# Taking the maximum over two key chunks from one tile and the positive part of a difference tile

**Profile.** How to read it: one execution, slowest core, us unless ns; L and a number is a source line. 1 busy time by engine, 2 the same in 40 slices (tenths; PEclk the granted TensorE clock), 3 DMA queues, 4 the chain that set the end, 5 groups by cost and what they waited for, 6 DMA issues and landing times. The chain is left out here.

```text
span 2693.1 us, 40170 instructions
## 1 busy us (share of the span) xinstructions
PE 2297.7 (85%) x14544; PEld 1027.6 (38%) x14544; DVE 1897.4 (70%) x3935; ACT 1412.1 (52%) x2105; POOL 352.5 (13%) x559
## 2 busy tenths in 40 slices
PE   4799999999997469999985997699999968979896
PEld 2333333333332133333333443333333333644473
DVE  4788898889882568888853554688888458437644
ACT  1066677677775105667761222147677623853582
POOL 2000000000000010000120000100001214313430
PEclk8599999999999658999986998589999778989898
DMA  4310100000000150111230001501212224613460
GB/s 174 59 25 7 27 7 11 7 12 7 8 2 4 51 110 7 28 34 29 36 47 2 1 0 60 102 7 27 38 29 33 47 72 153 194 54 117 161 192 16
DMA packets 78397, 134.42 MB, mean 50 GB/s; under 512 B 16784, under 2 KB 39056, under 8 KB 76176
## 3 DMA queue, kind: packets, MB, share of 16 engines
q1 hardware_dynamic: 74912, 121.82, 18.3%
q10 hardware_dynamic: 3312, 10.33, 1.3%
HBM read 58.90 MB, written 13.63 MB: 27 GB/s over the span
## 5 line engine op out<-in xcount | busy, mean ns | idle before, releaser
L700 ACT ACTIVATE att_probs<-psum 128x1024 f32<-128x1024 f32 (+3 forms) x1152 | 1037.9, 951 | 619.5 <-PE psum L748 617.7
L658 DVE TENSOR_REDUCE att_part_max<-psum 128x1 f32<-128x512 f32 x1792 | 1127.5, 683 | 161.8 <-PE psum L730 158.1
L730 PE MATMUL psum<-k_rows,att_q_rows 64*128 64x512 f32 (+3 forms) x2304 | 819.4, 484 | 100.5 <-DMA att_q_rows<-q_pieces 52.9
L730 PEld LDWEIGHTS psum<-k_rows,att_q_rows 64*128 64x128 f32 x2304 | 360.8, 197 | 757.4 <-DVE att_part_max L658 534.6
L773 PE MATMUL psum<-att_probs,v_aug 128*9 128x512 f32 (+3 forms) x3712 | 446.3, 555 | 19.2 <-ACT att_z_sb L692 19.0
L748 PE MATMUL psum<-att_q_rows,k_rows 64*128 64x512 f32 (+3 forms) x2304 | 421.4, 408 | 13.5 <-ACT att_probs L700 9.2
L655 DVE CUSTOM_DVE_ANT_0 att_masked<-psum,mask_max_sb 128x384 bf16<-128x384 f32 (+3 forms) x512 | 232.8, 486 | 82.2 <-PE psum L730 77.4
L748 PEld LDWEIGHTS psum<-att_q_rows,k_rows 64*128 64x128 f32 x2304 | 240.1, 194 | 90.1 <-ACT att_probs L700 57.8
L608 POOL TENSOR_SCALAR_AFFINE_SELECT att_probs<-att_probs 128x256 f32<-128x256 f32 x256 | 102.5, 406 | 814.3 <-ACT att_probs L700 812.0
L769 PE MATMUL psum<-att_probs,att_one_only 128*9 128x512 f32 (+3 forms) x1280 | 147.8, 534 | 10.2 <-ACT att_z_sb L692 10.0
L614 POOL TENSOR_SCALAR_AFFINE_SELECT att_diag<-att_probs 128x256 f32<-128x256 f32 x128 | 50.3, 407 | 718.4 <-ACT att_probs L700 631.6
(11 more groups left out here) (249 smaller groups left out, 1985.2 us busy)
## 6 DMA issues: line engine op xcount, KB each, us to landing
k_rows<-k_pieces SPq DMA_DIRECT2D x96, 256.0 KB, 8.1
lproj_swapped<-lproj_other SPq DMA_DIRECT2D x128, 128.0 KB, 2.1
latt_k<-local_k_T SPq DMA_DIRECT2D x32, 384.0 KB, 3.0
att_q_rows<-q_pieces SPq DMA_DIRECT2D x168, 64.0 KB
lproj_table<-in_tables SPq DMA_DIRECT2D x16, 512.0 KB, 4.3
latt_q<-local_q_T SPq DMA_DIRECT2D x32, 256.0 KB, 2.4
latt_v_seen<-local_v_tok SPq DMA_DIRECT2D x64, 128.0 KB, 2.4
latt_v_seen<-local_v_tok SPq DMA_DIRECT2D x32, 256.0 KB, 2.4
```

Of the source, the lines that this page charges most:

```text
L658: nc.vector.tensor_reduce(column, ring[e % NRING][:, 0:w], AX.X, ALU.max).then_inc(ring_free, 1)
L700: nc.scalar.activation(probs[s % NPROBS][:, pr, :, at:BANK], st[pr][:, :, at:BANK], ACT.Exp, scale=scale).then_inc(st_free, 1)
L730: nc.tensor.matmul(ring[e % NRING][:, 0:w], q_rows[u % NQ][rows, pr, qt * P:(qt + 1) * P].bitcast(F32R), k_rows[b][rows, pr, kc * BANK:kc ...
```

**Starting point.**

| what | value |
|---|---|
| measured runs | 2693.38 us median (2685.63 to 2704.46) |
| the profiled execution's own time | 2694.99 us, span 2693.1 us |
| TensorE busy over the span | 2297.7 us (85%) |
| VectorE busy over the span | 1897.4 us (70%) |
| ScalarE busy over the span | 1412.1 us (52%) |
| first attention, 500 to 600 us | PE 94.60, DVE 88.89, ACT 70.49 us; clock 1.00 |
| second attention, 1150 to 1200 us | PE 47.12, DVE 44.95, ACT 35.36 us; clock 1.00 |
| third attention, 1850 to 1900 us | PE 46.82, DVE 44.88, ACT 34.14 us; clock 1.00 |

**Task.**

```python
qk = jnp.einsum('bhqd,bhkd->bhqk', Q, K) * scale   # 16 heads, 2048 x 2048
p = jax.nn.softmax(qk, axis=-1)                    # first: over all keys; the others: causal
z = jnp.einsum('bhqk,bhkd->bhqd', p, v)            # first: p * triu
```

**Change tried.** For units with three or four key chunks, the maximum over key chunks 0 and 1 of one tile row is written as q·k0 + max(0, q·(k1 - k0)). The projection computes the difference k1 - k0 once, splits it into two pieces as it does the keys, and stores it ahead of chunk 0, so that the key tile in DRAM and SBUF grows from 2048 to 2560 columns. A tile with the difference ("rise") goes through the ring; ScalarE takes its positive part into SBUF; VectorE then adds the q·k0 tile to it and takes the maximum in one instruction. This is done for one tile in eight in a unit of four chunks: for lower tiles (i = 1) of 2 * chunks rows. The number of TensorE's tiles stays.

The stream of maxima is laid out anew in pairs, one pair to a step, with a part issued ahead of the products and a part behind. The causal order of units becomes all groups of the last chunk first, and so on downward; the key loads go to whichever of three buffers is needed latest. The copy of z on ScalarE moves ahead of both exponentials of its step.

```diff
+AHEAD = 4
+NRISE = 2
+RISE = -1
...
+                if n == 2:
+                    dve.wait_ge(full_done if rope else raw_free, 3)
+                    nc.vector.tensor_tensor(step[:, :], full[:, 2, :], full[:, 0, :], ALU.subtract).then_inc(step_done, 1)
...
-            rising = [(0, c) for c in range(NC)]
-            falling = [(g if c % 2 else NG - g, c) for c in reversed(range(NC)) for g in range(1, NG)]
-            self.units = rising + falling
+            self.units = [(g, c) for c in reversed(range(NC)) for g in ((0, 1, 2, 3) if c % 2 else (3, 1, 2, 0))]
...
+            pairs = self.pairs_of(u)
+            if u > 0:
+                free = self.blocks[u - 1] - self.blocks[u]
+                for n in range(free):
+                    pairs.insert(AHEAD + (n + 1) * (len(pairs) - n - AHEAD) // (free + 1) + n, ([], []))
...
+        start = len(self.pairs_of(0)) + AHEAD
+        self.opening = after[start]
...
+    def pairs_of(self, u):
+        chunks = self.units[u][1] + 1 if self.causal else NC
+        upper, lower = ([(r % 4, r // 4, kc, i) for r in range(8) for kc in range(chunks)] for i in range(2))
+        pairs = []
+        if chunks < 3:
+            for n in range(0, len(upper), 2):
+                pairs.append(([upper[n], lower[n]], [lower[n + 1], upper[n + 1]]))
+            return pairs
+        rows = [(r % 4, r // 4) for r in range(2 * chunks)]
+        lower = [tile for tile in lower if tile[:2] not in rows or tile[2] > 1]
+        for n, r in enumerate(rows):
+            a, d, f, h = upper[4 * n:4 * n + 4]
+            e, g = lower[2 * n:2 * n + 2]
+            pairs.append(([a, (*r, RISE, 1)], [(*r, 0, 1), d, e]))
+            pairs.append(([f, g], [h]))
+        return pairs
...
+                if e in plan.rises:
+                    pass
+                elif e in plan.based_on:
+                    qt, pr, kc, i = tile
+                    n = plan.based_on[e]
+                    dve.wait_ge(rise_full, n + 1)
+                    nc.vector.tensor_tensor_reduce(rise[n % NRISE][:, :], ring[e % NRING][:, :], rise[n % NRISE][:, :], 1.0, NEG,
+                                                   ALU.add, ALU.max, part_max[u % 2][:, (2 * i + pr) * 4 + qt, 0:1]).then_inc(ring_free, 1)
...
+            def take_rises(count):
+                for n in range(taken[0], count):
+                    e = plan.rises[n]
+                    act.wait_ge(ring_full, e + 1)
+                    if n >= NRISE:
+                        act.wait_ge(ring_free, plan.reduced[plan.rises[n - NRISE] + 1])
+                    nc.scalar.activation(rise[n % NRISE][:, :], ring[e % NRING][:, :], ACT.Relu).then_inc(rise_full, 1)
...
+                if s > 0:
+                    take_rises(sum(e < plan.after[s - 1] for e in plan.rises))
                 for pr in range(2):
                     act.wait_ge(st_full, 2 * s + pr + 1)
...
+            def bank_free(e):
+                if e in plan.rises:
+                    pe.wait_ge(rise_full, plan.rises.index(e) + 1)
+                else:
+                    pe.wait_ge(ring_free, plan.reduced[e])
...
-                maxima(plan.issued_by(u, (kb + 0.5) / plan.blocks[u]))
+                maxima(plan.before[s])
                 if s >= 2:
                     products(s - 2)
-                maxima(plan.issued_by(u, (kb + 1) / plan.blocks[u]))
+                maxima(plan.after[s])
```

More of the change, by code:

```diff
@@ L32 @@
 NRING = 3
-BEHIND = 6
-SPARE = 10
+AHEAD = 4
+NRISE = 2
+RISE = -1
 NPROBS = 3
@@ L271, in project @@
         piece = ctx.enter_context(nc.sbuf_tensor(f"{name}_piece", [P, NB, 2, BANK], F32))
+        step = ctx.enter_context(nc.sbuf_tensor(f"{name}_step", [P, BANK], F32))
+        step_piece = ctx.enter_context(nc.sbuf_tensor(f"{name}_step_piece", [P, 2, BANK], F32))
         sem = lambda n: ctx.enter_context(nc.semaphore(f"{name}_{n}"))
@@ L278, in project @@
         low_done = sem("low_done")
+        step_done = sem("step_done")
+        step_high = sem("step_high")
+        step_low = sem("step_low")
+        step_stored = sem("step_stored")
         v_full = sem("v_full")
@@ L315, in _ @@
                     dve.wait_ge(low_done, n - NB + 1)
+                    dve.wait_ge(step_done, 1)
                 if rope:
@@ L327, in _ @@
                     high(n - 1)
+                if n == 2:
+                    dve.wait_ge(full_done if rope else raw_free, 3)
+                    nc.vector.tensor_tensor(step[:, :], full[:, 2, :], full[:, 0, :], ALU.subtract).then_inc(step_done, 1)
+                if n == 3:
+                    dve.wait_ge(step_done, 1)
+                    nc.vector.tensor_scalar(step_piece[:, 0, :].bitcast(I32), step[:, :].bitcast(I32), HIGH, None,
+                                            ALU.bitwise_and).then_inc(step_high, 1)
             high(len(work) - 1)
@@ L343, in _ @@
                 nc.gpsimd.tensor_tensor(piece[:, n % NB, 1, :], full[:, n % NB, :], piece[:, n % NB, 0, :], ALU.subtract).then_inc(low_done, 1)
+                if n == 3:
+                    pool.wait_ge(step_high, 1)
+                    nc.gpsimd.tensor_tensor(step_piece[:, 1, :], step[:, :], step_piece[:, 0, :], ALU.subtract).then_inc(step_low, 1)
         @block.sync
@@ L350, in _ @@
                     for p in range(2):
-                        sp.dma_start(k_dram[:, p, :, chunk(c)], piece[:, n % NB, p, :]).then_inc(stored[n % NB], 16)
+                        sp.dma_start(k_dram[:, p, :, chunk(c + 1)], piece[:, n % NB, p, :]).then_inc(stored[n % NB], 16)
                 else:
                     sp.dma_start(q_dram[:, c].rearrange("n p s -> p n s"), piece[:, n % NB, :, :]).then_inc(stored[n % NB], 16)
+                if n == 4:
+                    sp.wait_ge(step_low, 1)
+                    for p in range(2):
+                        sp.dma_start(k_dram[:, p, :, 0:BANK], step_piece[:, p, :]).then_inc(step_stored, 16)
             for b in range(NB):
                 sp.wait_ge(stored[b], stores_before(b + NB * len(work[b::NB])))
+            sp.wait_ge(step_stored, 32)
 def divide_by_sums(nc, psum, name, z_T, den, den_rows, x_T, ident, wo=None, gate=None):
@@ L433, in __init__ @@
         self.k_loads = []
[L434 to L438, removed]
+        self.k_of = []
+        held = [None] * NK
+        for u, (g, c) in enumerate(self.units):
+            if g not in held:
+                ahead = [h for h, _ in self.units[u:]]
+                b = max(range(NK), key=lambda b: (held[b] is None, ahead.index(held[b]) if held[b] in ahead else len(ahead), -b))
+                last_use = max((v for v in range(u) if self.units[v][0] == held[b]), default=None)
+                held[b] = g
+                self.k_loads.append((g, b, c + 1 if causal else NC, last_use))
+            b = held.index(g)
+            self.k_of.append((b, sum(load[1] == b for load in self.k_loads)))
         self.blocks = [4 * (c + 1) if causal else NT for g, c in self.units]
@@ L441, in __init__ @@
         self.first_step = [sum(self.blocks[:u]) for u in range(len(self.units) + 1)]
-        tiles = [[(u, qt, pr, kc, i) for qt in range(4) for pr in range(2) for kc in range(c + 1 if causal else NC) for i in range(2)]
-                 for u, (g, c) in enumerate(self.units)]
         self.stream = []
+        self.rises = []
+        self.based_on = {}
         self.turn_at = []
         self.done_at = []
-        for u, mine in enumerate(tiles):
-            for n, tile in enumerate(mine):
-                if u > 0 and n == BEHIND:
+        self.begun_at = []
@@ new lines, in __init__ @@
+        after, before = [], []
+        for u in range(len(self.units)):
+            pairs = self.pairs_of(u)
[3 more added lines that the diff above has]
+                    pairs.insert(AHEAD + (n + 1) * (len(pairs) - n - AHEAD) // (free + 1) + n, ([], []))
+            self.begun_at.append(len(self.stream))
+            for n, (first, second) in enumerate(pairs):
+                for tile in first:
+                    if tile[2] == RISE:
+                        self.based_on[len(self.stream) + 1] = len(self.rises)
+                        self.rises.append(len(self.stream))
+                    self.stream.append((u, *tile))
+                after.append(len(self.stream))
+                if n == 1 and u > 0:
@@ L450, in __init__ @@
                     self.turn_at.append(len(self.stream))
                     self.stream.append((u - 1,))
-                self.stream.append(tile)
+                for tile in second:
+                    self.stream.append((u, *tile))
+                before.append(len(self.stream))
             self.done_at.append(len(self.stream))
         self.turn_at.append(len(self.stream))
-        self.stream.append((len(tiles) - 1,))
-        self.begun_at = [next(e for e, item in enumerate(self.stream) if item[0] == u and len(item) > 1) for u in range(len(tiles))]
@@ L458, in issued_by @@
-    def issued_by(self, u, share):
```

(72 more changed lines are left out.)

**Estimate beforehand.** The prediction took the ring and VectorE to set the first attention's pace before the change, TensorE after it. It summed about 85 + 30 - 8 = 107 us saved, giving 2588 us, range 2535 to 2650.

**Effect.** The kernel now needs 2.6% less time.

The changed kernel takes 2621.83 us (median of four runs, 2616.04 to 2628.09), against 2691.36 us for the kernel before on the same chip: a ratio of 0.9735, with a 95% interval of 0.9692 to 0.9779. The profiled execution has a span of 2617.6 us, against 2693.1 us.

The account below looks back on a forecast made before the run.

Parts of the forecast that it names:

- Two reductions against one combined add and maximum, 0.54 us of VectorE a replacement: In the first attention, each replacement takes about 0.54 us from VectorE, 0.27 us a step.
- ScalarE has room for the pass: In the first attention, ScalarE has almost 1 us a step free; the pass adds 0.30 us, reaching 2.24 us.
- The forecast's way to a slower kernel: Rise tile's trip through ScalarE delays exponentials and holds a bank; 240 passes exposed, about 2835 us; chance of slower 0.07.
- TensorE becomes the floor at 2.38 us a step: In the first attention, TensorE's own 2.38 us a step becomes the limit, above VectorE's 2.21 and ScalarE's 2.24 us.
- 2.55 to 2.6 us a step, so 80 to 90 us in the first attention: In the first attention, steps fall from 2.90 to 2.55 to 2.6 us, saving 80 to 90 us over 256 steps.
- 15 us from each causal attention, net of a longer opening: Each causal attention's 56 replacements save 30 us at most, counted as 15 for early maxima and empty pairs.
- 8 us for projections and longer key loads: Ahead of the attentions, the projections and longer key loads together cost some 8 us.

**Why the prediction was right, and where its steps missed.**

The kernel became 2.65% faster, and the main cause is that VectorE, which sets the pace of the maxima, has less to do. A step is 128 keys of a unit (512 queries of four heads), an opening the time from an attention's first maxima matmul to its first exponential, and a replacement two reductions exchanged for one combined add and maximum. With the new layout kept and only the replacement taken out (plain maxima tiles in the same places), the kernel took 2706.47 us: the replacement is worth 84.6 us, and all the rest of the change costs 16.1 us against the kernel before.

- **Two reductions against one combined add and maximum, 0.54 us of VectorE a replacement.** Right. The new instruction took 0.692 us, with an accumulator read of 0.083 us, against 0.686 and 0.083 us of the kernel before's masked reduction, by which it was priced (at 0.62 us, as instructions back to back overlap a little: four reductions of 0.683 us take 2.48 us). With the replacement VectorE's work in a step of the first attention is 2.24 us, without it, in the same layout, 2.50 us: 0.26 us a step, where 0.27 us was forecast.
- **ScalarE has room for the pass.** Right. It took 0.603 us, and ScalarE went from 70% to 85.5% busy. With the pass cut to 64 columns (0.229 us) the kernel took 2613.99 us in place of 2621.83 (the intervals overlap), and the step 2.525 us in place of 2.545. The forecast's way to a slower kernel was that the difference tile's trip through in-order ScalarE would delay everything behind it. In the first attention's steps this did not come: there the combined instruction waited 1.1 us for ScalarE in all. Elsewhere it did in small: 3.0, 2.9 and 3.0 us in the three openings and 5.8 us in the steps of each causal attention, 21.5 us in the whole kernel.
- **TensorE becomes the floor at 2.38 us a step.** Wrong. This number was one step of 2.90 us less the one wait of 0.52 us that the timeline of the kernel before shows in it. That step was on the diagonal, where the first attention has more products (24 product matmuls in place of 8); the mean from 200 to 700 us is 2.81 us. From 200 to 700 us TensorE's weight loads waited 202.8 us in 178 steps, 1.14 us a step, for reductions to free a bank. After the change they still wait 110.6 + 42.9 us in 196.5 steps, 0.78 us a step. VectorE goes on setting the pace: taking 0.26 us of its work out of a step made the step 0.235 us shorter (2.78 to 2.545 us, in the same layout), and it waits 0.31 us a step, as before. The replacement also has ScalarE, in place of VectorE, free one bank in eight; no run takes that apart from VectorE's smaller work. A step off the diagonal in the kernel before takes 2.68 us, with two waits of a weight load for VectorE, 1.38 us together (start, duration; the waits in brackets):

```profile
452.33 2.48 DVE L658 TENSOR_REDUCE att_part_max<-psum 128x1 f32<-128x512 f32 x4 [0.20 <-PE psum L730]
...
453.08 0.18 PEld L730 LDWEIGHTS psum<-k_rows,att_q_rows 64*128 64x128 f32 x1 [0.52 <-DVE att_part_max L658]
...
454.48 0.19 PEld L730 LDWEIGHTS psum<-k_rows,att_q_rows 64*128 64x128 f32 x2 [0.86 <-DVE att_part_max L658]
...
455.01 2.48 DVE L658 TENSOR_REDUCE att_part_max<-psum 128x1 f32<-128x512 f32 x4 [0.20 <-PE psum L730]
```

- **2.55 to 2.6 us a step, so 80 to 90 us in the first attention.** The end point was met (2.545 us), in part by luck: it was forecast as a TensorE floor of 2.38 us and some room for uneven groups of tiles, and it is VectorE's 2.24 us of work and 0.31 us of waiting. The starting point was missed: 2.81 us, not 2.90, and only 240 of the 256 steps have maxima beside them. (By the forecast's own numbers 256 steps give 77 to 90 us.) The first attention gave 61.9 us; 55.7 us of it go with the replacement, as 240 x (2.78 - 2.545) = 56 us.
- **15 us from each causal attention, net of a longer opening.** Mis-sized. They gave 8.6 and 11.3 us. The replacement is worth 15.3 and 13.5 us there, and the rest of the new layout takes 6.7 and 2.2 us back. The forecast took VectorE as about 90% busy, which was one stretch of 50 us; over the steps of the second attention it was 344.73 of 427.3 us, 81%. So less of what leaves VectorE comes off the time: there the replacement took 24.5 us of work from VectorE (311.3 to 286.8 us) and the steps became 15.3 us shorter (403.4 to 388.1 us). The long opening was the right worry: with the new order alone in the kernel before, it went from 17.7 to 47.0 us, and the two causal attentions lost 9.3 and 13.0 us in spite of shorter steps. In the openings the granted clock is 0.50 (1.2 GHz), and the replacement gives nothing: the second attention's opening is 48.3 us with it and without it. VectorE works 4.1 us less there, but the combined instruction waits 2.9 us for ScalarE and 0.9 us for TensorE.
- **8 us for projections and longer key loads.** Too little. Without the difference of key chunks and the longer loads the kernel took 2607.59 us: they cost 14.2 us, all in front of the attentions.

All three misses of size point the same way: the first attention was overdrawn by about 23 us (85 against 61.9), the causal pair by 10 us (30 against 19.9), and the work ahead of the attentions underpriced by 6 us (8 against 14.2). Together that is 39 us of the 107 us forecast; 68 us are left by this sum, and 69.5 us were measured. So the kernel came 34 us above the forecast of 2588 us, inside its range of 2535 to 2650 us, which is wide enough to hold these misses. Three things stay open: how the causal layout's cost divides between empty pairs, key loads and the order beyond the opening, since only the order was tried alone, with 13 key loads in place of 10 in each causal attention; the remaining 0.31 us a step in which VectorE waits; and why the untouched part behind the attentions was 10 us shorter in the profile after than in the one before (529.0 against 539.0 us).

**What to carry to other kernels.**

When one engine sets the pace and a neighbour has nearly a third of its time free, a trade of two passes on the first for one on each can pay even if the total work grows; price both passes by rows of the same shape. Take the step time and the waits from counts over a long stretch, not from one repetition in a timeline, and ask whether that repetition is a special one. Where nothing runs beside the traded passes, as in the openings, the round trip to the neighbour lies open and can use up what the trade saves. An order that brings the largest unit to the front pays for it in an opening in which no step runs yet.

**What was not expected of the hardware.**

In the projection VectorE's masking of 128x512 from SBUF, 0.42 us alone, stretches when GpSimd's subtraction runs beside it. Timeline of the changed kernel, third projection, first VectorE, then GpSimd (start, duration):

```profile
1613.84 0.42 DVE L315 TENSOR_SCALAR proj_piece<-proj_full 128x512 int32<-128x512 int32 x1
...
1622.67 1.30 DVE L315 TENSOR_SCALAR proj_piece<-proj_full 128x512 int32<-128x512 int32 x1 [0.74 <-DMA k_pieces<-proj_piece]
```

```profile
1622.42 1.27 POOL L358 TENSOR_TENSOR proj_piece<-proj_full,proj_piece 128x512 f32<-128x512 f32 x1
```

The mask started while the subtraction ran (1622.42 to 1623.69 us) and ended at 1623.97 us, 0.28 us after it. All five masks of this projection that took 0.66 to 1.30 us end 0.28 or 0.29 us after a subtraction. The Trainium skill, SBUF — State Buffer, section "Who interferes with whom", says that VectorE and GpSimd contend for a shared pair of ports by an exclusive lock; this trace agrees, with 1.30 us against 0.42 us. This is not new, as the kernel before has such a mask of 1.05 us, but there is more of it: the eight masks of the third projection take 6.0 us together, and 4.6 us with the difference of chunks left out. So the difference costs somewhat more than its own durations.

The positive part and the exponential take turns on ScalarE 240 times, and each attention has a single table load, as before (second attention of the changed kernel, by line):

```profile
L794 ACT ACT_TABLE_LOAD x1 | 1.3, 1283 | 0.0
```

The Trainium skill, ScalarE: Activation LUTs, section "Table sets: the hidden batching unit", says that cheap functions such as relu are in every set; the trace agrees, with one load of 1.283 us in the attention.
